# Token and probability transposes moved to DMA, and token scales stored as rows, in an attention and quantized feed-forward kernel

**Trace summary.** The page is one execution under the profiler, slowest core; times in us unless marked ns, Lnnn a source line. Parts: engine busy times, 40 slices in busy tenths (PEclk is TensorE's granted clock), DMA queues, the critical chain, the costliest instruction groups (busy, mean ns, idle before and its releaser), DMA issues.

```text
span 3228.1 us, 47328 instructions; the slowest of 8 cores (3185.1 to 3228.1 us)
## 1 busy us (share of the span) xinstructions
PE 2888.3 (89%) x15204; PEld 1438.9 (45%) x15204; DVE 2221.4 (69%) x2814; ACT 1607.1 (50%) x2005; POOL 811.6 (25%) x1231
## 2 busy tenths in 40 slices
PE   5678877887788779978999999999999999999997
PEld 2444444444444445433444444444444444444443
DVE  0434556634346554499888888988888898888880
ACT  2344333344433323255566556656665665656563
POOL 0000000000001000013344434434443443344331
PEclk9889999998899889999999999999999999999999
DMA  7699799998979998334564665556466656646556
GB/s 133 91 146 141 110 124 161 138 141 112 145 119 143 111 146 92 61 72 118 149 168 154 167 170 151 169 155 173 147 169 167 161 162 161 176 142 166 154 146 171
DMA packets 250244, 458.44 MB, mean 142 GB/s; under 512 B 91008, under 2 KB 95360, under 8 KB 241808
## 3 DMA queue, kind: packets, MB, share of 16 engines
q1 hardware_dynamic: 235520, 415.56, 61.6%
q0 software_dynamic: 14480, 39.85, 7.2%
HBM read 352.52 MB, written 92.31 MB: 138 GB/s over the span
## 4 chain that ended last, share of the span: by engine, by line
PE 62%; DMA 18%; DVE 9%; issue 6%; ACT 3%; POOL 0%; SPq 0%; DVEq 0%; another core or an unknown queue 0%; ACTq 0%; POOLq 0%
PE ps L695 23%; PE ps L660 21%; DMA stage<-w1t 9%; DMA stage<-w2t 8%; PE ps L630 5%; PE ps L615 4%; PE ps L538 4%; PE ps L558 3%; DVE HI L922 2%; DMA WkS<-wk 1%; DVE H L887 1%; DVE H L881 1%; DVE hs L864 1%; PE ps L547 1%; ACT ob L1068 1%
## 5 line engine op out<-in xcount | busy, mean ns | idle before, releaser
L660 PE MATMUL ps<-XQ,w1r 128*128 128x512 bf16 x4096 | 931.7, 381 | 23.4 <-DVE hs L864 21.3
L695 PE MATMUL ps<-w2r,HQ 128*128 128x512 fp8e4 x4096 | 931.0, 380 | 15.0 <-ACT ob L1068 13.7
L1029 ACT ACTIVATE H<-H,convb,tapw 128x512 f32<-128x512 f32 x512 | 388.6, 806 | 590.6 <-DVE H L887 590.5
L660 PEld LDWEIGHTS ps<-XQ,w1r 128*128 128x128 fp8e4 x4096 | 400.9, 98 | 506.0 <-issue 34.6
L695 PEld LDWEIGHTS ps<-w2r,HQ 128*128 128x128 bf16 x4096 | 398.9, 98 | 506.0 <-issue 37.4
L864 DVE TENSOR_TENSOR hs<-ps,sxb 128x1024 f32<-128x1024 f32 x256 | 312.1, 1219 | 193.6 <-PE ps L660 191.7
L476 POOL COPY hs<-carry 128x4 f32<-128x4 f32 x256 | 207.6, 811 | 607.9 <-DVE H L887 558.2
L881 DVE SCALAR_TENSOR_TENSOR H<-hs,tapa 128x512 f32<-128x512 f32 x512 | 359.8, 743 | 0.0
L887 DVE SCALAR_TENSOR_TENSOR H<-hs,tapb,H 128x512 f32<-128x512 f32 x512 | 359.8, 743 | 0.0
L455 POOL TENSOR_SCALAR small<-small 128x1 f32<-128x1 f32 x64 | 17.4, 271 | 1251.3 <-DVE small L813 1189.5
L538 PE MATMUL ps<-Wv,XT 128*128 128x512 bf16 x1024 | 256.9, 401 | 78.3 <-ACT PT L973 64.9
(11 more groups left out here) (100 smaller groups left out, 2347.9 us busy)
## 6 DMA issues: line engine op xcount, KB each, us to landing
w2r<-w2q_s SPq DMA_DIRECT2D x256, 512.0 KB, 3.6
w1r<-w1q_s SPq DMA_DIRECT2D x256, 256.0 KB, 3.2
xres<-x SPq DMA_DIRECT2D x64, 512.0 KB, 19.7
x_s<-x2b SPq DMA_DIRECT2D x64, 512.0 KB
stage<-w1t SPq DMA_DIRECT2D x32, 1024.0 KB, 19.8
stage<-w2t SPq DMA_DIRECT2D x32, 1024.0 KB, 20.0
ob<-x_s POOLq DMA_DIRECT2D x64, 512.0 KB, 7.2
y<-ob SPq DMA_DIRECT2D x64, 512.0 KB, 5.7
```

Source lines behind the costliest of these rows:

```text
L660: mm = e.matmul(bank(2 * half + c), w1r[n % 6][:, cd * 256 + c * 128:cd * 256 + (c + 1) * 128], XQ[u % 2][:, cd * 512:(cd + 1) * 512], sta ...
L695: mm = e.matmul(bank(4 + 2 * q + h), HQ[:, k * 512 + tok:k * 512 + tok + 128], w2r[m % 4][:, c * D + h * 512:c * D + (h + 1) * 512], start ...
L1029: e.activation(hslot(2 * P + c), hslot(2 * P + c), AF.Silu, bias=convb[:, ch:ch + 1], scale=tapw[:, ch:ch + 1]).then_inc(S["aSilu"], 1)
```

**Old kernel.**

- time, median of 3: 3238.88 us
- profiled execution: 3229.6 us, span 3228.1 us on its slowest core
- PE, DVE, ACT, POOL busy: 89%, 69%, 50%, 25% of the span
- chain that ended last: PE 62%, DMA 18% (9% `stage<-w1t`, 8% `stage<-w2t`), DVE 9%, issue 6%, ACT 3%

**Reference program.**

```python
Q, K, V = x @ Wq, x @ Wk, x @ Wv
w = softmax(causal(Q @ K.T / 32))
x = layernorm(x + w @ V)
h = act_quant(x) @ weight_quant(w1).T        # 1024 -> 4096
h = silu(depthwise_conv1d(h, conv_w, conv_b))  # 3 taps over time
y = act_quant(h) @ weight_quant(w2).T        # 4096 -> 1024
out = layernorm(x + y)
# act_quant: one scale of 127 / max|row| for each token
```

**Modification.** Tokens are no longer transposed by TensorE (X units): SyncE issues a transposing DMA from the cast tokens `xb` to `XT`, both in SBUF. Probabilities likewise go from `Pb` to `PT` by a transposing DMA, with two buffers `PT`; the exponential of tile t now waits until the transpose of tile t-1 has landed. `xb` becomes one buffer after the first tiles. The token scales, stored before by each tile as 128 separate 4-byte elements, are transposed on TensorE for four tiles at a time (C units, `c_unit`) and stored as four rows of 512 bytes.

```diff
@@ head_units, inner_units, outer_units
-    return ([("X", t, 0) for t in range(AHEAD)]
-            + [("V", t, h) for h in range(2) for t in range(AHEAD)]
+    return ([("V", t, h) for h in range(2) for t in range(AHEAD)]
...
-    p = [("P", t - 1, g) for g in range((t - 1) % NTS // 8 + 1)] if t else []
-    v = values_of(t) if t % NTS else []
-    x = [("X", t + AHEAD, 0)] if t + AHEAD < NT else []
-    mixed = [u for pair in itertools.zip_longest(p, v) for u in pair if u]
-    return mixed + x
+    return values_of(t) if t % NTS else []
...
+            + ([("C", t // 4 - 1, 0)] if t % 4 == 2 and t >= 6 else []))
@@ tiles
-    PT = at("PT", T, BF16, oB + 4096)
+    PT = [at(f"PT{k}", T, BF16, (oB + 4096, oD + 43008)[k]) for k in range(2)]
-    xb = [at(f"xb{k}", D, BF16, oD + 40960 + 2048 * k) for k in range(2)]
+    xb = at("xb", D, BF16, oD + 40960)
+    sxrow = [at(f"sxrow{k}", 128, F32, oD + 47104 + 512 * (k + 1)) for k in range(2)]
@@ SyncE
+            def transpose_x(t):
+                w.wait_ge(S["vC"], t + 1)
+                if t > AHEAD:
+                    w.wait_ge(S["pS"], t - AHEAD - 1)
+                e.dma_start_transpose(
+                    XT[t // 4 % 6][:, :].rearrange("p (c q) -> p c q", q=512)[
+                        :, :, t % 4 * 128:(t % 4 + 1) * 128],
+                    cast_of(t)[:, :]).then_inc(slot("xtr", t)[0], 16)
+
+            def transpose_p(t):
+                w.wait_ge(S["aS"], t + 1)
+                if t >= 2:
+                    w.wait_ge(S["pA"], t - 1)
+                n = t % NTS + 1
+                e.dma_start_transpose(
+                    PT[t % 2][:, 0:128 * n].rearrange("p (c q) -> p c q", q=128),
+                    Pb[:, 0:128 * n]).then_inc(slot("pt", t)[0], 16)
...
-                e.dma_start(d_sx[t * 128:(t + 1) * 128].unsqueeze(1), sxa[:, t:t + 1]
-                            ).then_inc(slot("sxo", t)[0], 16)
...
+            def store_scales(u):
...
+                e.dma_start(d_sx[512 * u:512 * (u + 1)].rearrange("(q p) -> q p", p=128),
+                            sxrow[u % 2][0:4, :]).then_inc(slot("sxo", u)[0], 16)
...
             for t in range(7):
                 load_xres(t)
+            for t in range(AHEAD + 1):
+                transpose_x(t)
             for t in range(NT):
+                if t + AHEAD + 1 < NT:
+                    transpose_x(t + AHEAD + 1)
+                transpose_p(t)
                 if t >= 2:
                     store_x2(t - 2)
+                if t % 4 == 3 and t >= 7:
+                    store_scales(t // 4 - 1)
@@ TensorE
-            def x_unit(t, b):
...
-            def p_unit(t, g, b):
...
+            def c_unit(u, b):
+                w.wait_ge(S["vU"], 6 * (4 * u + 3) + 2)
+                return e.transpose(bank(b)[0:4, 0:128], sxa[:, 4 * u:4 * u + 4], identF[:, :])
...
             def values(t):
-                w.wait_ge(*evicted(("P", t, i // 8)))
+                w.wait_ge(*slot("pt", t))
@@ VectorE, cast_tokens
-                if t >= 2:
-                    w.wait_ge(S["pRing"], RING_NO[("X", t - 2, 0)] + 1)
+                if t > AHEAD:
+                    w.wait_ge(*slot("xtr", t - 1))
+                elif t >= 2:
+                    w.wait_ge(*slot("xtr", t - 2))
@@ ScalarE
+            def scales_row(u, b):
+                if u >= 2:
+                    w.wait_ge(*slot("sxo", u - 2))
+                return e.copy(sxrow[u % 2][0:4, :], bank(b)[0:4, 0:128])
...
             def exponent(t):
                 n = 128 * (t % NTS + 1)
                 w.wait_ge(S["vS"], 3 * t + 3)
+                if t:
+                    w.wait_ge(*slot("pt", t - 1))
...
-                inner = inner_units(t)
-                k = max([n for n, u in enumerate(inner) if u[0] == "P"], default=-1) + 1
-                ring(inner[:k])
                 exponent(t)
-                ring(inner[k:])
+                ring(inner_units(t))
                 ring(outer_units(t))
```

More of the change, by code:

```diff
@@ L1 @@
 import functools
-import itertools
 import numpy as np
@@ L99, in outer_units @@
     return (([] if t % NTS else values_of(t))
-            + ([("Q", b, 2 * (t % 2) + k) for k in range(2)] if 2 * b < NT else []) + means)
+            + ([("Q", b, 2 * (t % 2) + k) for k in range(2)] if 2 * b < NT else []) + means
+            + ([("C", t // 4 - 1, 0)] if t % 4 == 2 and t >= 6 else []))
 def build_program():
@@ L197, in build_program @@
     QT = [at(f"QT{k}", ND * 256, BF16, oD + 32768 + 4096 * k) for k in range(2)]
-    xb = [at(f"xb{k}", D, BF16, oD + 40960 + 2048 * k) for k in range(2)]
-    colsum = at("colsum", 16, F32, oD + 45056)
+    xb = at("xb", D, BF16, oD + 40960)
+    colsum = at("colsum", 16, F32, oD + 47104)
+    sxrow = [at(f"sxrow{k}", 128, F32, oD + 47104 + 512 * (k + 1)) for k in range(2)]
     V = at("V", NTS * D, BF16, oD + 49152)
@@ L232, in cast_of @@
     def cast_of(t):
-        return (xb0 if t < AHEAD else xb)[t % 2]
+        return xb0[t % 2] if t < AHEAD else xb
     stage_sems = (
-        "pRing pS pA pF1 pX pTm pBc pF2 "
+        "pRing pS pA pC pF1 pX pTm pBc pF2 "
         "vW vC vS vL vU vTern vMean vE vT vM vF vQ "
-        "aInit aRing aS aN aAbs aX aSilu aMag aSq aQ aYe aYs aY "
+        "aInit aRing aC aS aN aAbs aX aSilu aMag aSq aQ aYe aYs aY "
         "gInit gN gFill gSave gClr gM gY").split()
     S = {n: es.enter_context(nc.semaphore(n)) for n in stage_sems}
-    NSLOT = {"c": 4, "wq": 1, "wk": 2, "wv": 2, "xr": 8, "x2o": 2, "xqo": 2,
+    NSLOT = {"c": 4, "wq": 1, "wk": 2, "wv": 2, "xr": 8, "xtr": 8, "pt": 2, "x2o": 2, "xqo": 2,
              "sxo": 2, "pl": 2, "pst": 2, "xq": 2, "sxb": 2, "xqx": 1,
@@ L260, in tokens_of @@
     def tokens_of(t):
-        return evicted(("X", t, 0))
+        return slot("xtr", t)
     def hslot(q, n=1):
@@ L321, in store_ternary @@
                             ).then_inc(slot("pst", m)[0], 16)
+            def store_scales(u):
+                if u < NU - 1:
+                    w.wait_ge(*evicted(("C", u, 0)))
+                else:
+                    w.wait_ge(S["aC"], 1)
+                e.dma_start(d_sx[512 * u:512 * (u + 1)].rearrange("(q p) -> q p", p=128),
+                            sxrow[u % 2][0:4, :]).then_inc(slot("sxo", u)[0], 16)
             def load_tokens(u):
@@ L338, in load_scales @@
                     w.wait_ge(S["vE"], NP * (u - 1))
-                t = min(4 * u + 4, NT - 1)
-                for k in (t - 1, t):
+                for k in (u, min(u + 1, NU - 1)):
                     w.wait_ge(*slot("sxo", k))
@@ L403, in _ @@
                     store_x2(NT - 1)
+                if n == 7:
+                    store_scales(NU - 1)
                 if 6 <= n + 5 < PAIRS:
@@ L552, in q_unit @@
             def q_unit(g, k, b):
+                w.wait_ge(*tokens_of(2 * g))
                 w.wait_ge(*tokens_of(2 * g + 1))
@@ L594, in ring @@
                         mm = q_unit(u[1], u[2], b)
-                    elif u[0] == "X":
-                        mm = x_unit(u[1], b)
                     elif u[0] == "S":
@@ L599, in ring @@
                     else:
-                        mm = p_unit(u[1], u[2], b)
+                        mm = c_unit(u[1], b)
                     mm.then_inc(S["pRing"], 1)
@@ L629, in values @@
                     for h in range(2):
-                        mm = e.matmul(bank(4 + h), PT[:, c * 128:(c + 1) * 128],
+                        mm = e.matmul(bank(4 + h), PT[t % 2][:, c * 128:(c + 1) * 128],
                                       V[:, c * D + h * 512:c * D + (h + 1) * 512],
@@ L685, in second_layer @@
                 if m == 0:
-                    w.wait_ge(S["vL"], 5 * NT)
+                    w.wait_ge(S["aC"], 1)
                     w.wait_ge(S["aX"], NP)
@@ L726, in _ @@
                     values(NT - 1)
+                if n == 6:
+                    w.wait_ge(S["vL"], 5 * (NT - 1) + 2)
+                    c_unit(NU - 1, 4).then_inc(S["pC"], 1)
                 for v in scales_of(n):
@@ L853, in _, with free_pt @@
             hv = [h[:, :].rearrange("p (c k) -> p c k", k=514) for h in hs]
+            def free_pt(P):
+                if P == 10:
+                    w.wait_ge(S["pA"], NT)
             def evict(P):
@@ L878, in taps @@
                     w.wait_ge(S["vQ"], (q - RING) // 4 + 1)
+                free_pt(P)
+                if P == 11:
+                    w.wait_ge(*slot("sxo", NU - 2))
+                    w.wait_ge(*slot("sxo", NU - 1))
                 for c in range(2):
@@ L955, in ring @@
                     src = bank(6 + r % 2)
+                    if u[0] == "C":
+                        scales_row(u[1], 6 + r % 2).then_inc(S["aRing"], 1)
+                        continue
                     if u[0] == "V":
@@ L962, in ring @@
                         dst = QT[u[1] % 2][:, u[2] * 512:(u[2] + 1) * 512]
-                    elif u[0] == "S":
+                    else:
                         dst, src = colsum[:, :], src[:, 0:16]
```

(7 more changed lines are left out.)

**After the run.** New time over old: 0.9053, so faster.

| | before | changed |
|---|---|---|
| time, median of 4 | 3237.84 us | 2930.45 us |
| ratio | | 0.9053, 95% interval 0.9032 to 0.9073 |
| profiled execution: span of the slowest core | 3228.1 us | 2928.5 us |
| granted clock, mean by core | 0.947 to 0.966 | 0.990 to 0.993 |

Single executions of every kernel, of before too, are now and then some per cent longer, with one die at a lower clock; the ratios leave them out.

What follows compares the result with a forecast made beforehand. It saw the attention stage held by TensorE matmuls alternating with staging loads late in a full DMA queue. Transposes 91 us plus idle time 60 to 110, less some 10 for the head: about 190 us less, 3,050 us, range 2,950 to 3,220.

Steps and rivals of the forecast that it cites:

- the full DMA queue: Attention stage: DMA engines 88 to 98% busy at few bytes per microsecond, staging loads needing 19.8 us to land.
- the reason given for the packets' price: Scale stores, 62 in the queue's 300 to 1,300 us: four-byte packets, 128 per store, cost about 1 us each.
- the queue's excess share: DMA queue, 300 to 1,300 us: 158 MB would need about 570 us, shows 1,120; most excess from four-byte packets.
- the transposes' own price: New transposing DMAs in the attention stage: each should issue in 1.5 to 3 us and land in 4 to 8.
- mostly hidden: Next exponential's wait for the probability transpose: a tile has about 12 us for it, so little shows.
- how much idle time comes back: TensorE idle time ahead of the transposes, 130 us over 64 tiles: 60 to 110 us counted as gain.
- 91 for the transposes: TensorE, attention stage: probability and token transposes removed, 91 us scaled to all 64 tiles.
- 10 for the head: Head of the kernel, before the attention stage: may lose some 10 us.
- The way to the other side: Attention stage: queue stays full, transposes land in about 20 us, 23 us loop per tile, about 3,400 us; slower 0.15.

**Why the prediction was too cautious.**

The prediction said 3,050 us (2,950 to 3,220); the changed kernel took 2930.45 us where the kernel before took 3237.84. The direction and the cause named for the full DMA queue held; one term of the sum was far too small, one was missing, and the reason given for the packets' price was incomplete.

**The main cause.** In each tile the kernel before stored 128 scales as 128 packets of four bytes to neighbouring addresses in DRAM. With these stores alone replaced by rows of 512 bytes the kernel took 3036.68 us: about two thirds of the gain, with all transposes still on TensorE. A store of the same form added to the changed kernel brought it to 3524.79 us; with its 128 targets 64 bytes apart instead of 4 it took 2933.70. What costs is many small packets to neighbouring targets, not their number and not their size alone.

**Right: the queue was full because of the scale stores.** The prediction put the queue's excess share down to the four-byte packets at about 1 us each. Comparing the queue with and without these stores (300 to 900 us) gives 1.3 us of one engine for each. But the time doesn't pass in these packets, whose own records last 9 ns in the median: packets of 2 to 8 KB of the other transfers become long, 1,922 of them over 1 us against 154 with the scale rows. And the prediction took the size of the packets for the reason, which isn't enough: four bytes to targets 64 or 512 bytes apart cost nothing that the time shows. For this change the two readings give the same forecast; for a kernel that merely spaces its scales out they would not. Two smaller readings were slightly off, without effect on the sum: the DMA engines were 87 to 98% busy, not 88 to 98, and the 278 KB of probabilities a tile are 272 in the units of the 256 KB of tokens beside them.

**Nearly right: the transposes' own price.** Issue was put at 1.5 to 3 us and landing at 4 to 8. In the attention stage of the changed kernel issue took 1.24 us for tokens and 1.48 for probabilities, and landing 3.7 and 4.3 us (medians), so three of the four lie just under what was said. That these waits would be mostly hidden held: the exponential of a tile waits for the transpose of the tile before, but in 64 tiles these waits sum up to 0.4 us on ScalarE.

**The step that failed: how much idle time comes back.** The prediction counted the idle time directly ahead of the transposes, 130 us, and of that 60 to 110 us, since a part would return ahead of other matmuls; its gain of about 190 us uses the upper end (91 for the transposes, 110, less 10 for the head). The gain was 307 us. From the first scores to the first matmul of the feed-forward stage TensorE stood idle for 1252.5 - 1015.2 = 237 us before and 943.8 - 897.7 = 46 us in the changed kernel: 191 us came back. Nearly all of the 237 us were waits for ScalarE's evictions, and more than half of them stood ahead of other matmuls, not of the transposes (L573 and L580). The two longest groups, from 90 to 1,343 us (total us, times, longest):

```profile
PE ps L573 <- ACT V L973: 68.7, 9, 17.8
PE ps L538 <- ACT PT L973: 64.9, 10, 17.1
```

The evictions were late where ScalarE itself waited for staging loads (102 us of direct waits before, 4.4 after), and these landed in 20 us instead of 7 to 8. ScalarE's waits of before and after, from 100 to 1,060 us (total us, times, longest):

```profile
ACT stage L994 <- DMA stage<-w2t: 55.8, 16, 13.5
ACT stage L994 <- DMA stage<-w1t: 46.2, 16, 11.7
```

```profile
ACT stage L1027 <- DMA stage<-w1t: 4.4, 6, 1.5
ACT Pb L1011 <- DMA PT<-Pb: 0.4, 1, 0.4
```

A cause that works through a queue frees every wait behind that queue, and has to be sized by the idle time of the whole stage. The kernel with the scale rows alone shows it: it is 201 us faster without one transpose moved, and TensorE's idle time in the stage is at most 1059.1 - 958.5 = 101 us, so at least 136 of the 191 us came back with the rows alone.

**The term left out: the clock.** TensorE's granted clock in the attention stage was 0.92 of the full 2.4 GHz, and is 1.00 in the changed kernel. The same 1,088 matmuls of the weighted values took 269.9 us before and 245.3 after, the 1,024 of the V projections 256.9 and 238.5. The trace of before shows where the slow ones stand, in one tile (weight loads start with their matmuls; start us, us, instructions, idle before):

```profile
714.98 1.91 ACT L994 ACTIVATE stage<-stage 128x2048 f32<-128x2048 f32 x1 [2.34 <-DMA stage<-w2t]
...
718.11 1.90 ACT L973 COPY PT<-ps 128x1024 bf16<-128x1024 bf16 x2
...
719.36 1.01 PE L573 MATMUL ps<-identB,xb 128*128 128x128 bf16 x8 [4.96 <-ACT PT L973]
...
721.92 0.15 PEld L630 LDWEIGHTS ps<-V,PT 128*128 128x128 bf16 x1 [0.28 <-issue]
722.35 0.15 PEld L630 LDWEIGHTS ps<-V,PT 128*128 128x128 bf16 x1 [0.28 <-issue]
...
724.40 4.42 PEld L630 LDWEIGHTS ps<-V,PT 128*128 128x128 bf16 x21 [0.20 <-issue]
```

ScalarE waits for a staging load, evicts late, and TensorE has been idle for 4.96 us; then its matmuls follow one another at 0.43 us, and later ones of the same line at 0.21 (21 in 4.42 us). The granted clock is 0.51 from 719.0 to 724.4 us, which is the level of 1.2 GHz, and 1.00 from there to 729.0. So idle time costs a second time, here about 43 us in the two groups of matmuls above. The Trainium skill says that idle time lowers the clock ("TensorE: Matmul & The Clock Gate", Part 1: the array's clock falls to half when TensorE has been idle); the trace agrees, with 0.51 behind the idle time. In the changed kernel with the old store put back, where TensorE waits 481 us for transposed probabilities, the stage's clock is 0.83 and the same 1,088 matmuls take 341.4 us.

**What the transposes themselves brought.** From the rows alone (3036.68 us) to the whole change the time falls by another 106 us. The attention stage gets 115 us shorter: TensorE loses 45 us of probability and 41 us of token transposes, and the rest is about the size of the waits around them. The head gets 15 us longer. The prediction had put 91 us for the transposes, which holds, and 10 for the head; against the kernel before the head is 17 us longer, because the first projections wait for transposed tokens.

**The way to the other side was real.** It was told as a queue that stays full, a loop of 23 us a tile and 3,400 us. With the old scale store kept and the transposes moved, the loop is 23.7 us a tile and the time 3510.67 us. The loop was sized well and the time too low, because the prediction compared it with 20.5 us a tile, and the kernel before took 1252.5 / 64 = 19.6. The same transposes cost 8% beside the old store and bring 3.5% (2930.45 / 3036.68) beside the rows. It was the other half of the change that took the condition away.

**What to carry to other kernels.**

When a queue's share is high while its bytes per microsecond are low, look for stores of one element per partition to neighbouring addresses, and turn them into rows before moving more work to the DMA engines: here the same transposes cost 8% without the rows and bring 3.5% with them. Size such a relief by the idle time of the whole stage and the clock that comes back with it, not by the waits next to the lines that go away.

**What the runs showed of the hardware that was not expected.**

The price of a small packet to DRAM depends on its neighbours. 128 packets of four bytes in each tile cost 591 us over 64 tiles when the targets are 4 bytes apart (3524.79 against 2933.70 us), and at most 3 us at 64 or 512 bytes apart; 128 packets of 256 bytes, 512 apart, cost nothing either. The price isn't seen in the small packets themselves (9 ns in the median) but in the larger packets of other transfers, the longest of which takes 10.6 us in the kernel before and 2.3 with the scale rows alone (300 to 900 us). Spacings between 4 and 64 bytes, packets of 5 to 511 bytes close together, and fewer engines writing, were not tried, so where the step lies and what the engines wait for stays open.

The Trainium skill ("DMA: Bandwidth & Descriptors", Specifications) gives 512 bytes as the least transfer for line rate and says that below it the DMA engine does a read-modify-write. The stores of 4 bytes 64 apart and of 256 bytes lie below that figure as the old one does. Here the measurement decides: they raised the queue's share by some points at most (72.4% without, 75.6% with 4 bytes 64 apart, 77.2% with 256 bytes) and the time not at all, so in this kernel it is the close neighbourhood of small targets that has the price.
